# A one-core decoder layer: the last quarter in two halves, all engine orders rewritten, some buffers cleared earlier, and 8 of 32 softmax units exponentiated straight from PSUM

## The chip, the cores and the metric

The kernel runs on one core of a Trainium2 chip. The metric is the device time of one execution in microseconds (us). Its engines are TensorE (PE), VectorE (DVE), ScalarE (ACT), GpSimd (POOL) and SyncE (SP, which here only issues DMAs). Each works through its own list of instructions in order; the lists meet only in semaphores.

## The reference

32 sequences of 64 tokens with 128 features pass one decoder layer. Everything is float32.

```
aiv = x @ W_aiv                              # 128 -> 3 x 1024
a = sigmoid(a_proj + decay_bias); i = sigmoid(i_proj)
signal = sqrt(max(1 - a*a, 1e-8)) * (i * v)  # then a linear recurrence along the 64 tokens
x1 = layernorm(x + states @ W_mix + b_mix)
x2 = layernorm(x1 + mask * (attention(x1, ctx, ctx) @ Wp.T + bp))   # 16 heads of width 8, masked keys
out = layernorm(x2 + shared_expert(x2) + top-2 of 8 experts(x2))    # weights sqrt(softplus(logit)), experts with silu
```

## The kernel before

The 2048 tokens are 16 tiles of 128 tokens (two sequences to a tile) and 4 groups of 4 tiles (512 tokens). For each group `g` and each of 8 blocks of 128 recurrent channels `ct`, TensorE makes three projections of 128x512 (`project_a`, `project_i`, `project_v`, line 473), ScalarE the two sigmoids (`gate_a` L986, `gate_i` L995), a square (L1005) and a square root (L1011), GpSimd clamps the gate (`clamp`, L336), and VectorE does five passes: a scan of the gate (`decay`, L1491), `gate_input` (L1482), `root_input` (L1500), `limit` (L1509) and a scan of the state (`state`, L1516). `mix` (L492) multiplies the states by `W_mix`.

Attention of a group has 8 softmax units of 8 heads each, 128x512 scores in one PSUM bank. For a unit `U`, `score_max` (L1527) takes the maximum of each head, `shift` (L1537, VectorE) subtracts it on the way from PSUM to the buffer `prob` (4 buffers in turn), `exps` (L1017, ScalarE) exponentiates 128x512 in place, `turn_probs` (L542) transposes it, `probs_copied` (L1024) copies it back and `values` (L556) multiplies by the values. `attend` (L1550, L1554) divides by the sums. Then follow, once for a group: `turn_attn`, `attn_copied` (L1043), `out_proj` (L578), `residual2` (L1590) with the statistics of the norm, `inverse_root` on GpSimd (L343, L346), `normalise` (L1061, 4 instructions), `turn_x2` (L586), `x2_copied` (L1048), `logits` (L595), five `hidden` products (L607), the routing (`route_*`), `silu` (L1086), `turn_cf`, `combine_copied` (L1055), `spread_cf` (L623), `weigh` (L1679), `experts_out` (L644), `residual3` (L1599), a norm, and `store`.

Every engine's order over all groups is a list written out by hand at the end of its block; on TensorE each entry names the event after which its PSUM bank is free (`after=`), and the banks stand in a table `BANKS`. The recurrence of group `g` runs beside the attention of group `g-1` and the experts of the group before that. ScalarE's list holds explicit loads of function tables (`table(...)`), 61 of them.

At the start GpSimd makes constants and then does four clamps, `spaces()` and the other clamps; `spaces()` clears `kexp` (two buffers of 128x2048) and `v2` (two of 128x1152). `kexp` is later filled with the keys by 128 small DMAs, which wait for the clearing. The weights `W_aiv` come in four DMAs of 384 KB, two channel blocks each. VectorE has `stage_b_constants` (L1464 to L1469, and a split of the bias `bp` into three parts, L1454 to L1459) near the start of its list; `split_b2` does the same split of another bias later.

Of the kernel before, what the change touches and what calls it, by code (L numbers as in the profile page):

```python
# [20 lines left out]
def decoder_layer(nc, x, ctx_in, mask, w_aiv, decay_bias, w_mix, b_mix, wp, bp, routing_w,  # L21
# [31 lines left out]
    with ExitStack() as stack:  # L53
# [3 lines left out]
        def sem(name):  # L57
# [92 lines left out]
        waiv_in = [sem(f"waiv_in{n}") for n in range(4)]  # L150
# [50 lines left out]
            "prep": "0370354333210",  # L201
            "za": "10076406426573406332146022227627",
            "zi": "42256127722632352177026240600306",
            "zv": "75730631716524471621057120167576",
            "mix": "0333",
            "turned": "3741",
            "x1": "1605",
            "scores": "71061645467541655441634537160476",
            "probs": "75456445067652246722272557535242",
            "values": "0213465214647164",  # L210
            "attn": "6320",
            "out": "4046",
            "x2": "5126",
            "logits": "1013",
            "hidden": "46120070772031037061",
            "cf": "2522",
            "spread": "0762217434134570",
            "y": "1073",
# [5 lines left out]
        parts = MT + 2  # L224

# [3 lines left out]
        def _(sp):  # L229
# [4 lines left out]
            for n in range(4):  # L234
                cols = slice(n * REC // 4, (n + 1) * REC // 4)
                sp.dma_start(waiv_sb[:, :, cols], w3[:, :, cols]).then_inc(waiv_in[n], 16)
# [42 lines left out]
            def store(g):  # L279
                sp.wait_ge(xn_made[3], (g + 1) * TG)  # L280
                sp.dma_start(out_t[:, g * TG:(g + 1) * TG, :], r3[:, :, :]).then_inc(out_done, 16)
# [13 lines left out]
            sp.wait_ge(out_done, 16 * GROUPS)  # L295

        @block.gpsimd
        def _(pool):
# [39 lines left out]
            def inverse_root(n, g):  # L338

                pool.wait_ge(dev_made[n], 2 * g + 1)  # L340
                if g:
                    pool.wait_ge(xn_made[n], g * TG)
                nc.gpsimd.tensor_tensor(rstd[n][:, :], ve[n][:, :], minus_half[:, :], ALU.pow).then_inc(root_made[n], 1)  # L343
                pool.wait_ge(root_made[n], g + 1)
                pool.wait_ge(dev_made[n], 2 * g + 2)
                nc.gpsimd.tensor_tensor(drop[n][:, :], less[n][:, :], rstd[n][:, :], ALU.mult).then_inc(rstd_made[n], 1)  # L346
# [18 lines left out]
            def spaces():  # L365
                for n in range(2):
                    nc.gpsimd.memset(kexp[n][:, :, :, :], 0.0).then_inc(kexp_cleared, 1)
                for n in range(2):
                    step(nc.gpsimd.memset(v2[n][:, :, :, :], 0.0))
                    step(nc.gpsimd.memset(v2[n][0:S, :, :, DK:VC], 1.0))  # L370
                    last = nc.gpsimd.memset(v2[n][S:P, :, :, VC + DK:2 * VC], 1.0)
                    if n == 0:
                        step(last)
                last.then_inc(v2_cleared, 1)
                pool.wait_ge(v2_cleared, 1)
# [5 lines left out]
            spaces()  # L381
# [8 lines left out]
            values2(0, behind=(a_clamped, 12))  # L390
            inverse_root(1, 0)
            clamp(1, 4)
            clamp(1, 5)
            clamp(1, 6)
            clamp(1, 7)
            clamp(2, 0)
            values2(1, behind=(a_clamped, 17))
            clamp(2, 1)
            clamp(2, 2)
# [3 lines left out]
            values2(2, behind=(a_clamped, 22))  # L403
            clamp(2, 6)
            inverse_root(1, 1)
            clamp(2, 7)
            inverse_root(2, 0)
# [5 lines left out]
            inverse_root(1, 2)  # L413
            clamp(3, 5)
            clamp(3, 6)
            clamp(3, 7)
            inverse_root(2, 1)
            inverse_root(3, 0)
            inverse_root(1, 3)
            inverse_root(2, 2)  # L420
            values2(3, behind=(rstd_made[2], 3))
            inverse_root(3, 1)
            inverse_root(3, 2)
            inverse_root(2, 3)
            inverse_root(3, 3)

        @block.tensor
        def _(pe):
# [35 lines left out]

            def project(g, ct, part, what, ready, after):

                if g == 0:
                    pe.wait_ge(prep_copied, 1)
                    pe.wait_ge(waiv_in[ct // 2], 16)
                elif ct == 0:  # L470
                    pe.wait_ge(prep_copied, prep_at(f"x{g}"))
                emptied(after)
                nc.tensor.matmul(held(what, g * CT + ct)[:, :], waiv_sb[:, part, ct * P:(ct + 1) * P],  # L473
                                 xT[:, g * TOK:(g + 1) * TOK], start=True, stop=True).then_inc(ready, 1)
# [86 lines left out]
            def turn_attn(g, after=None):  # L561
                pe.wait_ge(attn_made, (g + 1) * TG)
                emptied(after)
                for t in range(TG):
                    last = nc.tensor.transpose(tile(held("attn", g), t), attn[:, t, :], ident[:, :])
                last.then_inc(attn_turned, 1)

            def out_proj(g, after=None):

                if g == 0:  # L570
# [3 lines left out]
                nc.tensor.matmul(held("out", g)[:, :], three[:, :], bp_bf[:, None, :].to_broadcast([ROWS, TG, D]),  # L574
                                 start=True, stop=False, skip_group_check=True)
                pe.wait_ge(attnT_made, g + 1)
                for t in range(TG):
# [1418 lines left out]
```

## Time and profile before

| | |
|---|---|
| median of 3 runs | 306.73 us (305.71 to 309.19) |
| profiled execution | 306.72 us, span of its instructions 304.9 us |
| mean granted TensorE clock | 0.967 of full speed |
| busy, share of the span | PE 84%, DVE 83%, ACT 77%, POOL 22% |

The span runs from the first instruction to the last; the time has 1.8 us more around it. An engine is busy while an instruction of it runs; starts of back-to-back instructions can lie closer together than their durations. DMA engines are nearly idle after the first 25 us.

### The profile page before, as it was taken

The numbers are of one execution on the slowest core, as the hardware profiler recorded it, in microseconds if no ns is written. First come the engines' busy times: TensorE is split into PE (matmuls) and PEld (weight loads), VectorE is DVE, ScalarE is ACT, GpSimd is POOL, SyncE is SP. The second block draws the span as 40 slices with busy tenths as digits, with TensorE's granted clock in tenths as the row PEclk, the third lists the DMA queues.
The fourth block names the chain that finished last, engine by engine and source line by source line (L and its number), as shares of the span: only waits on it lengthen the run. The fifth ranks groups of instructions, "written<-read, shape, count | busy, mean of one in ns | idle before, by whom it ended". The sixth has DMA issues, their size and how long they took to land.

```text
span 304.9 us, 4830 instructions
## 1 busy us (share of the span) xinstructions
PE 255.8 (84%) x1474; PEld 132.7 (44%) x1474; DVE 252.8 (83%) x577; ACT 236.2 (77%) x367; POOL 68.0 (22%) x88
## 2 busy tenths in 40 slices
PE   3999868997899999879699799967979899993990
PEld 1443224333344455333334265525546736681470
DVE  2399999999999998998988788998899798743532
ACT  4499689859999998898948998999884467932732
POOL 5287210653513004530000020050000150003001
PEclk9999999999999999999969999999999999997697
DMA  6999000000000000000000000000001000010101
GB/s 192 291 225 196 25 1 2 10 12 12 6 13 4 9 12 0 0 2 8 11 5 12 2 4 0 2 10 11 14 2 37 0 1 3 2 34 0 35 2 34
DMA packets 18533, 9.48 MB, mean 31 GB/s; under 512 B 2757, under 2 KB 18508, under 8 KB 18508
## 3 DMA queue, kind: packets, MB, share of 16 engines
q1 hardware_dynamic: 18448, 9.16, 13.3%
q8 instruction: 12, 0.20, 0.3%
q14 instruction: 13, 0.11, 0.1%
q10 hardware_dynamic: 60, 0.02, 0.0%
HBM read 7.07 MB, written 1.05 MB: 27 GB/s over the span
## 4 chain that ended last, share of the span: by engine, by line
ACT 32%; PE 30%; DVE 18%; issue 15%; POOL 2%; DMA 2%; ACTq 0%; DVEq 0%; SPq 0%; POOLq 0%
PE bank L473 7%; PE bank L644 4%; PE bank L607 4%; ACT r L1061 4%; PE bank L492 3%; PE bank L556 3%; ACT probT L1024 3%; ACT prob L1017 3%; DVE h_buf L1516 2%; ACT q_buf L1005 2%; ACT hs L1086 2%; DVE h_buf L1491 2%; PE bank L530 2%; ACT iv_buf L995 2%; DVE q_buf L1500 2%
## 5 line engine op out<-in xcount | busy, mean ns | idle before, releaser
L473 PE MATMUL bank<-xT,waiv_sb 128*128 128x512 f32 x192 | 97.2, 622 | 11.0 <-DVE iv_buf L1482 4.2
L473 PEld LDWEIGHTS bank<-xT,waiv_sb 128*128 128x128 f32 x192 | 34.0, 194 | 51.9 <-issue 31.2
L336 POOL TENSOR_SCALAR a_buf<-a_buf 128x512 f32<-128x512 f32 x32 | 28.9, 903 | 102.0 <-ACT a_buf L986 100.6
L1491 DVE TENSOR_TENSOR_SCAN h_buf<-a_buf,restart 128x520 f32<-128x520 f32 x32 | 40.4, 1262 | 9.2 <-POOL a_buf L336 9.1
L1516 DVE TENSOR_TENSOR_SCAN h_buf<-a_buf,q_buf 128x520 f32<-128x520 f32 x32 | 40.3, 1261 | 0.1
L343 POOL TENSOR_TENSOR rstd<-ve,minus_half 128x4 f32<-128x4 f32 x12 | 15.6, 1300 | 106.3 <-DVE less L1571 106.0
L492 PE MATMUL bank<-h_buf,wmix_sb 128*128 128x512 f32 x64 | 32.7, 602 | 0.0
L1061 ACT ACTIVATE r<-r,drop,rstd 128x128 f32<-128x128 f32 x48 | 19.7, 481 | 15.5 <-POOL drop L346 15.5
L986 ACT ACTIVATE a_buf<-bank,vec 128x512 f32<-128x512 f32 x32 | 21.8, 687 | 9.3 <-PE bank L473 7.1
L607 PE MATMUL bank<-attnT,w_sb 128*128 128x512 f32 (+1 forms) x40 | 23.7, 694 | 2.4 <-ACT attnT L1048 2.0
L556 PEld LDWEIGHTS bank<-v,probT 128*64 128x64 f32 x512 | 18.0, 140 | 16.5 <-issue 11.4
L556 PE MATMUL bank<-v,probT 128*64 128x18 f32 x512 | 20.8, 215 | 4.4 <-ACT probT L1024 1.8
L542 PE MATMUL bank<-ident,prob 128*128 128x128 f32 x128 | 20.3, 284 | 4.3 <-ACT prob L1017 2.1
L1509 DVE SCALAR_TENSOR_TENSOR q_buf<-h_buf,q_buf 128x520 f32<-128x520 f32 x32 | 23.7, 743 | 0.0
L1500 DVE SCALAR_TENSOR_TENSOR q_buf<-q_buf,iv_buf 128x512 f32<-128x512 f32 x32 | 23.4, 736 | 0.0
L1482 DVE TENSOR_TENSOR iv_buf<-bank,iv_buf 128x512 f32<-128x512 f32 x32 | 21.6, 678 | 1.8 <-PE bank L473 1.8
L1527 DVE TENSOR_REDUCE smax<-bank 128x8 f32<-128x512 f32 x32 | 21.4, 680 | 1.9 <-PE bank L530 1.9
L1537 DVE TENSOR_TENSOR prob<-bank,smax 128x512 f32<-128x512 f32 x32 | 21.9, 686 | 1.3 <-PE bank L542 0.9
L995 ACT ACTIVATE iv_buf<-bank 128x512 f32<-128x512 f32 x32 | 18.9, 597 | 4.3 <-PE bank L473 4.2
L1024 ACT ACTIVATE probT<-bank 128x512 f32<-128x512 f32 x32 | 18.7, 587 | 4.2 <-PE bank L542 2.3
L1017 ACT ACTIVATE prob<-prob 128x512 f32<-128x512 f32 x32 | 19.5, 624 | 3.1 <-DVE prob L1537 2.9
L542 PEld LDWEIGHTS bank<-ident,prob 128*128 128x128 f32 x128 | 14.6, 143 | 16.4 <-issue 8.7
(202 smaller groups left out, 420.6 us busy)
## 6 DMA issues: line engine op xcount, KB each, us to landing
ctx_key<-in_ctx_dram SPq DMA_DIRECT2D x2, 1024.0 KB, 13.7
kexp<-cT SPq DMA_DIRECT2D x128, 8.0 KB
waiv_sb<-in_L_attn_W_aiv_dram SPq DMA_DIRECT2D x4, 384.0 KB, 5.8
x_nat<-in_x_dram SPq DMA_DIRECT2D x4, 256.0 KB, 7.0
ctx_nat<-in_ctx_dram SPq DMA_DIRECT2D x4, 256.0 KB, 4.0
out_dram<-r SPq DMA_DIRECT2D x4, 256.0 KB, 2.3
wmix_sb<-in_L_attn_W_mix_dram SPq DMA_DIRECT2D x1, 512.0 KB, 6.9
w_sb<-in_L_ffn_rW_dram SPq DMA_DIRECT2D x2, 256.0 KB
```

The source lines that it names most:

```text
L336: nc.gpsimd.tensor_scalar(seqs(a_buf, ct), seqs(a_buf, ct), 1.0, TINY, ALU.min, ALU.max).then_inc(a_clamped, 1)
L473: nc.tensor.matmul(held(what, g * CT + ct)[:, :], waiv_sb[:, part, ct * P:(ct + 1) * P], xT[:, g * TOK:(g + 1) * TOK], start=True, stop=Tr ...
L492: nc.tensor.matmul(held("mix", g)[:, :], wmix_sb[:, ct, :], seqs(h_buf, ct), start=(ct == 0), stop=(ct == CT - 1)).then_inc(mix_done, 1)
L542: last = nc.tensor.transpose(tile(held("probs", U), p), tile(prob[u % PB], p), ident[:, :])
L556: last = nc.tensor.matmul(held("values", T)[b * S:(b + 1) * S, pair * 2 * VC:(pair + 1) * 2 * VC], probT[u % 2][:, p * P + b * S:p * P + ( ...
L607: nc.tensor.matmul(held("hidden", g * (MT + 1) + m)[0:width, :], w1_sb[:, m * P:m * P + width], x2T[:, :], start=True, stop=True).then_inc ...
L1017: nc.scalar.activation(prob[u % PB][:, :], prob[u % PB][:, :], ACT.Exp).then_inc(exp_made, 1)
L1024: nc.scalar.activation(probT[u % 2][:, :], held("probs", U)[:, :], ACT.Copy).then_inc(prob_copied, 1)
L1061: nc.scalar.activation(r[:, t, :], r[:, t, :], ACT.Identity, bias=drop[n][:, t:t + 1], scale=rstd[n][:, t:t + 1]).then_inc(xn_made[n], 1)
L1491: nc.vector.tensor_tensor_scan(h_buf[:, ct, :], a_buf[:, ct, :], restart[:, :], 0.0, ALU.mult, ALU.add).then_inc(g_made, 1)
L1500: nc.vector.scalar_tensor_tensor(seqs(q_buf, qn), seqs(q_buf, qn), CLAMP, toks(iv_buf[:, qn, :]), ALU.max, ALU.mult).then_inc(sig_made, 1)
L1516: nc.vector.tensor_tensor_scan(h_buf[:, ct, :], a_buf[:, ct, :], q_buf[:, n % RING, :], 0.0, ALU.mult, ALU.add).then_inc(h_made, 1)
```

## The change

1. The last group is cut in two chunks of two tiles from `turn_attn` on: `CHUNKS` lists five chunks, the first three being whole groups. Attention output, second norm, routing, experts, third norm and store run over chunks, on half the columns for the last two. The recurrence, the first norm and the softmax stay by groups.
2. For the units 2, 5, 8, 11, 14, 17, 20 and 23 there is no `shift`: `score_max` gives the negated maximum, and `exps_biased` on ScalarE reads the scores from PSUM, one instruction of 128x64 per head with the negated maximum as bias. ScalarE now waits itself for the maximum and for the transposes of the unit four before.
3. `kexp` is cleared by VectorE after its first constants, and `v2` by GpSimd before its first clamp.
4. `W_aiv` comes in five DMAs, the first two of one channel block each.
5. All lists are written anew, with the table of banks; ScalarE's has 52 table loads, 41 of them (before: 55) ahead of `mix_copied(3)`. TensorE has one group of four transposes without use (`warm_up`).

```diff
+        WAIV_PARTS = ((0, 1), (1, 2), (2, 4), (4, 6), (6, 8))
...
+        BIASED = (2, 5, 8, 11, 14, 17, 20, 23)
+        CHUNKS = ((0, 4), (4, 4), (8, 4), (12, 2), (14, 2))
...
-            def inverse_root(n, g):
+            def inverse_root(n, i, first, wide, before):
...
-            def spaces():
-                for n in range(2):
-                    nc.gpsimd.memset(kexp[n][:, :, :, :], 0.0).then_inc(kexp_cleared, 1)
-                for n in range(2):
-                    step(nc.gpsimd.memset(v2[n][:, :, :, :], 0.0))
...
+            for n in range(2):
+                step(nc.gpsimd.memset(v2[n][:, :, :, :], 0.0))
...
             clamp(0, 3)
-            spaces()
             clamp(0, 4)
...
+            for n in range(2):
+                nc.vector.memset(kexp[n][:, :, :, :], 0.0).then_inc(kexp_cleared, 1)
...
+            def warm_up(n, to, after=None):
...
+                for t in range(TG):
+                    nc.tensor.transpose(tile(bank[to], t), ident[:, :], ident[:, :])
...
+            def exps_biased(g, u):
+                U = g * UNITS + u
+                act.wait_ge(max_made, U + 1)
+                act.wait_ge(prep_copied, prep_at("rw"))
+                if U >= PB:
+                    act.wait_ge(prob_turned, U - PB + 1)
+                for h in range(HH):
+                    at = slice(h * S, (h + 1) * S)
+                    last = nc.scalar.activation(prob[u % PB][:, at], held("scores", U)[:, at], ACT.Exp, bias=smax[:, u, h:h + 1])
+                last.then_inc(exp_made, 1)
...
-                nc.vector.tensor_reduce(smax[:, u, :], s3(held("scores", U)[:, :]), AXX, ALU.max).then_inc(max_made, 1)
+                nc.vector.tensor_reduce(smax[:, u, :], s3(held("scores", U)[:, :]), AXX, ALU.max,
+                                        negate=U in BIASED).then_inc(max_made, 1)
```

TensorE's end, from `turn_probs(3, 4)` on (before, the experts of group 2 were mixed in between and all of group 3 followed `values(3, 7)`):

```diff
+            turn_probs(3, 4, after=(silu_made, 15))
+            out_proj(3, after=(shifted, 24))
...
+            values(3, 7)
+            turn_attn(4, after=(prob_copied, 29))
+            turn_x2(3, after=(attn_made, 15))
+            out_proj(4, after=(prob_copied, 31))
+            hidden(3, 0, after=(x2T_made, 4))
+            logits(3, after=(prob_copied, 30))
+            turn_x2(4, after=(res_made[2], 4))
...
+            experts_out(3, 5)
+            turn_cf(4, after=(hw_made, 15))
...
+            experts_out(4, 5)
```

ScalarE's end, from the copy of the last attention output on:

```diff
+            attn_copied(4)
+            x2_copied(3)
+            table("silu_and_others")
+            silu(3, 0)
+            table("natural_log_exp_and_others")
+            route_exp(3)
+            normalise2(4)
+            route_ln(3)
+            table("sqrt_and_others")
+            route_sqrt(3)
+            table("silu_and_others")
+            silu(3, 1)
+            x2_copied(4)
+            silu(3, 2)
+            combine_copied(3)
+            silu(3, 3)
+            silu(3, 4)
+            table("natural_log_exp_and_others")
+            route_exp(4)
+            normalise3(2)
+            route_ln(4)
+            table("sqrt_and_others")
+            route_sqrt(4)
+            table("silu_and_others")
+            silu(4, 0)
+            silu(4, 1)
+            combine_copied(4)
+            silu(4, 2)
+            silu(4, 3)
+            silu(4, 4)
+            normalise3(3)
+            normalise3(4)
```

## Rows read from the trace of the kernel before

**Rows 1.** The page: busy us, share of the span, instructions of each engine.
```profile
PE 255.8 (84%) x1474; PEld 132.7 (44%) x1474; DVE 252.8 (83%) x577; ACT 236.2 (77%) x367; POOL 68.0 (22%) x88
```
**Rows 2.** The page: the chain that ended last, share of the span by engine.
```profile
ACT 32%; PE 30%; DVE 18%; issue 15%; POOL 2%; DMA 2%; ACTq 0%; DVEq 0%; SPq 0%; POOLq 0%
```
**Rows 3.** Busy time by stretch; the line of columns stands first.
```profile
core 0: us, PE busy (x) PEld busy (x) DVE busy (x) ACT busy (x) POOL busy (x), PEclk, DMA share, GB/s
12.40:62.20 49.80, 42.48 (x113) 17.86 (x112) 49.26 (x60) 42.78 (x67) 20.39 (x21) 1.00 0.45 88
62.20:110.00 47.80, 44.15 (x219) 19.20 (x218) 47.03 (x72) 44.00 (x65) 15.04 (x14) 1.00 0.05 10
110.00:233.90 123.90, 107.13 (x716) 56.53 (x715) 111.89 (x262) 106.95 (x160) 18.41 (x22) 0.97 0.04 8
233.90:272.00 38.10, 36.26 (x331) 23.93 (x330) 28.74 (x102) 24.90 (x45) 5.69 (x8) 1.00 0.03 8
272.00:304.90 32.90, 18.71 (x91) 12.06 (x89) 13.62 (x72) 12.65 (x25) 3.61 (x6) 0.79 0.06 17
```
**Rows 4.** Groups by line and shape, ScalarE and `shift`: busy us, mean ns | idle before.
```profile
L1537 DVE TENSOR_TENSOR prob<-bank,smax 128x512 f32<-128x512 f32 x32 | 21.9, 686 | 1.3 <-PE bank L542 0.9
L986 ACT ACTIVATE a_buf<-bank,vec 128x512 f32<-128x512 f32 x32 | 21.8, 687 | 9.3 <-PE bank L473 7.1 <-DVE h_buf L1516 2.1
L1024 ACT ACTIVATE probT<-bank 128x512 f32<-128x512 f32 x32 | 18.7, 587 | 4.2 <-PE bank L542 2.3 <-PE bank L556 1.9
L975 ACT ACTIVATE wpT<-bank 128x128 f32<-128x128 f32 x1 | 0.3, 285 | 0.0
```
**Rows 5.** Timeline of ScalarE near the end: start us, us, instruction.
```profile
264.20 1.15 ACT L1017 ACTIVATE prob<-prob 128x512 f32<-128x512 f32 x2
...
285.74 1.28 ACT L1411 ACT_TABLE_LOAD   x1
287.04 0.23 ACT L1076 ACTIVATE rt<-rt 128x32 f32<-128x32 f32 x1
...
300.56 1.65 ACT L1061 ACTIVATE r<-r,drop,rstd 128x128 f32<-128x128 f32 x4 [8.50 <-POOL drop L346]
```
**Rows 6.** Timeline of the start: first product, first scan, the clearing.
```profile
6.42 2.05 PE L473 MATMUL bank<-xT,waiv_sb 128*128 128x512 f32 x2 [1.73 <-DMA waiv_sb<-in_L_attn_W_aiv_dram]
...
12.40 1.24 DVE L1491 TENSOR_TENSOR_SCAN h_buf<-a_buf,restart 128x520 f32<-128x520 f32 x1 [9.14 <-POOL a_buf L336]
...
17.96 4.10 POOL L367 MEMSET kexp<- 128x2048 f32 x2
18.38 1.88 DVE L1466 CAST iota_f<-iota_i 128x32 f32<-128x32 int32 x1
...
25.11 0.21 POOL L371 MEMSET v<- 64x64 f32 x1
```
**Rows 7.** VectorE's three-part splits by line: ns min/median/max, first and last start.
```profile
L1454 DVE CAST b_part<-bp_rows x3: 225/720/1790, 20.4 to 23.6; 81x128 bf16<-81x128 f32 x3
L1454 DVE CAST b_part<-b_rows x3: 213/222/223, 172.2 to 173.3; 81x128 bf16<-81x128 f32 x3
```
**Rows 8.** Timeline of the end: last scan, last attend and what follows.
```profile
232.62 1.24 DVE L1516 TENSOR_TENSOR_SCAN h_buf<-a_buf,q_buf 128x520 f32<-128x520 f32 x1
...
271.63 0.35 DVE L1554 SCALAR_TENSOR_TENSOR attn<-bank,vec,rden 128x128 f32<-128x128 f32 x1
...
272.85 0.60 ACT L1043 ACTIVATE attnT<-bank 128x512 f32<-128x512 f32 x1 [2.87 <-PE bank L565]
...
283.72 5.77 PE L607 MATMUL bank<-attnT,w_sb 128*128 128x512 f32 x8 [0.38 <-DVE lg L1607]
...
293.20 3.84 PE L644 MATMUL bank<-w_sb,ctx_nat 128*128 128x128 f32 x32
...
299.25 1.01 POOL L343 TENSOR_TENSOR rstd<-ve,minus_half 128x4 f32<-128x4 f32 x1 [20.67 <-DVE less L1571]
...
302.23 0.37 SPq L281 DMA_DIRECT2D out_dram<-r  x1
```

## The prediction before the run

> **What bounds the kernel now.** I read the page first: three engines are busy 77% to 84% of the span [rows 1], so no single one is the bound over the whole run, and the chain that ended last is shared between ScalarE (32%), TensorE (30%) and VectorE (18%) [rows 2]. Then I cut the run where the limit changes [rows 3], by the marks of [rows 6, 8]. From 12.4 to 62.2 us VectorE works 49.26 of 49.8 us: it is the bound. From 62.2 to 233.9, where the last scan of a state ends (232.62 + 1.24), VectorE works 158.9 of 171.7 us, TensorE 151.3 and ScalarE 151.0: all near full, so a saving on one of them counts only as far as the others follow. From 233.9 to 272.0, the last group's attention beside the experts of group 2, TensorE works 36.3 of 38.1 us and the others under 29. The last 32.9 us are a chain of single steps: no engine is busy more than 57%, and TensorE's granted clock averages 0.79, so it falls from 2.4 to 1.2 GHz for a part of it. I price the change in three parts: up to the last scan, the 38 us of the last attention, and the end.
>
> **ScalarE before the last scan.** A table load lasts 1.28 us and the next instruction starts 1.30 us after the load did [rows 5]; say 1.29. 55 loads stand ahead of `mix_copied(3)` before and 41 after: 14 x 1.29 = 18.1 us gone. The Trainium skill, page "ScalarE: Activation LUTs", section "What ACT_TABLE_LOAD costs", puts a switch of tables at about 2.66 us with a drain behind the load, which would make it 37 us; the rows show no such drain, and the sum goes by them.
>
> Against that stand the eight biased units. A 128x512 exponential costs ScalarE 1.15 - 0.62 = 0.53 us when another follows [rows 5]. No row shows an exponential of 128x64 with a bias. A copy from PSUM takes 587 ns for 512 columns and 285 for 128 [rows 4], 0.79 ns a column, so 64 columns would take 235 ns; a bias per partition adds 100 ns (687 against 587, same shape) [rows 4]; consecutive instructions overlap by about 0.09 us (four norm instructions of 0.48 us in 1.65 us are 0.39 us apart) [rows 5]. That makes 0.235 us each, 1.9 us a unit. Below, with the bias for nothing, it is 0.135 each, 1.1 a unit; above, 0.39 each as the norm's instructions, 3.1 a unit. I take 1.9, because the gate is the nearest row with a bias from PSUM. Eight units add 8 x (1.9 - 0.53) = 11.0 us (4.6 to 20.6), all ahead of the last scan. ScalarE's net there is -7.1 us (-13.5 to +2.5).
>
> **VectorE before the last scan.** Eight `shift`s of 0.69 us vanish [rows 4]; with the overlap of neighbours about 0.62 each, 5.0 us. The other saving lies in `stage_b_constants`. GpSimd clears `kexp` and `v2` from 17.96 to 25.3 us while VectorE, from 18.38 to about 25.6, does small casts: the first lasts 1.88 us for 32 columns [rows 6], and the split of `bp` has casts of up to 1.79 us where the same cast in the later split takes 0.22 [rows 7]. The three casts alone took 2.7 us against 0.66; with the others of this stretch I put the excess at 4 us. VectorE was the bound there. After the change the clearing is over before this, but clamps run beside the casts, so 2 to 4.5 us come back; I take 4. The clearing of `kexp` on VectorE, at GpSimd's 4.1 us if no faster [rows 6], falls into the 9.1 us that VectorE idles before its first scan at 12.4; `v2` on GpSimd (about 3 us) ends before the first clamp. If the two slow each other, the first clamp is up to 1 us late. So VectorE has 9 us less (7 to 10).
>
> ScalarE's own new waits: for the maximum (ahead of which VectorE did the same wait for TensorE's scores) and for the transposes of four units before. `shift` had that second wait, and sat idle only 1.3 us over 32 instructions, 0.9 of it for the transposes [rows 4]. What now queues behind it are ScalarE's gates; I cost it at nothing, at most 1 us.
>
> **The first weights.** The first product waits 1.73 us for a 384 KB load and starts at 6.42 [rows 6]. With half of it first, 0.5 to 1 us is gained for the first scan. SP issues one DMA more ahead of the other inputs, which are needed many microseconds later, so that costs nothing.
>
> **Sum up to the last scan.** Neither engine can run ahead of the other, so I let the smaller saving, ScalarE's 7.1 us, govern, and leave the rest (2 us of VectorE, 0.7 of the load) as room. TensorE's work is unchanged. GpSimd's lists shift (`values2(2)` and `(3)` at other places) but it is busy 22% [rows 1]. Last scan: 233.9 - 7.1 = 226.8.
>
> **The last attention.** Here TensorE is the bound. Counting its list from `mix(3,7)` to `values(3,7)`, the new one has more in it: a part of the experts of group 1 and one of group 2 (3.84 us for four parts [rows 8], so 0.96 each), half a `turn_attn` and half an `out_proj`, together about 2.6 us. They were done elsewhere before, and a part of them fills pauses (1.8 us here): +1.5 us (0 to +2.6), 39.6 us. The last `attend` ends at 266.4 instead of 272.0.
>
> **The end.** Before, from the end of the last `attend` (271.98) to 304.9: 32.9 us [rows 8]. After, only two tiles are left to begin, and the chunk before is on its way; ScalarE's list becomes the chain, since it alternates between both. Turning and copying the attention took until 272.85 + 0.60, 1.5 us for four tiles [rows 8]: 0.7 for two. Then ScalarE works through seven table loads (9.0 us), six norm instructions at 0.39 (2.3), six small routing ones at 0.22 (1.3), five copies and ten `silu` of half width (about 0.3 and 0.4 each, from 587 and 687 ns less the overlap and 256 columns at 0.79 ns: 5.5): 18.1 us, plus about 0.7 where it waits for a norm or the routing on VectorE: 19.5 us after the last `attend`. Then come the experts of two tiles (half of 3.84 and of a part more: 2.4), residual and statistics (from 297.04 to 299.25 for four tiles, so 1.2 for two), GpSimd 1.3, two norm instructions 0.9, and the store 2.7 [rows 5, 8]: 28.0 us, so -4.9. Here lies a cost that the halving brings: four of these seven loads would not be there with one pass. The product `hidden` ran 0.72 us an instruction (5.77 / 8) [rows 8] in this stretch of lower clock; if the last experts still run at such a rate, 1.5 us more. If the store or the norm of the chunk before overlap better, 1.5 less. Range -3.4 to -6.4.
>
> **Total.** 304.9 - 7.1 + 1.5 - 4.9 = 294.4, plus 1.8 around the span: 296.2. The profiled execution took 306.72 and the median is 306.73, so nothing is to be rescaled. I say 296.
>
> **Rivals.**
> (a) The saved work turns into waits. The chain holds 15% "issue" and hands over from engine to engine [rows 2]; a new order can be worse balanced, and nothing in this trace shows how well the new one fits. If the first part gains nothing: 306.7 + 1.5 - 4.9 = 303.3. Against it: VectorE's 49 us at full load and the casts beside the clearing are a cost that no order hides [rows 3, 6].
> (b) The end is not shorter, because ScalarE's extra loads and small pieces eat what the halves give (4 x 1.29 = 5.2 us is the size of the gain): 306.7 - 7.1 + 1.5 = 301.1. For it: ScalarE worked 12.65 of 32.9 us [rows 3], after about 22.
> (c) Slower: the small exponentials cost far more than the bias rows say, say 0.48 us each without overlap, as one norm instruction lasts. A unit takes 3.84 us, eight add 26.5, ScalarE gets 8.4 us more before the last scan and bounds it: 306.7 + 8.4 + 1.5 - 4.9 = 311.7. It decides from about 0.40 us an instruction on, where the total is back at 306.7 (8 x (8 x 0.40 - 0.53) = 21.4, less 18.1, is 3.3, against 1.5 - 4.9 = -3.4). For it: the copy's 587 and 285 ns show a fixed part of 185 ns that eight pieces pay eight times [rows 4]. The Trainium skill, page "VectorE: DVE Perf Modes", section "The TRN2 errata — SBUF-src ops pay a fixed extra latency per instruction", asks for tiles of 512 elements or more for that reason, which speaks against cutting one instruction of 512 into eight of 64. Against it: back-to-back instructions here overlap [rows 5].
> (d) The early clearing only moves the collision: VectorE's `kexp` and GpSimd's `v2` delay the first clamp, and clamps slow the casts just as the clearing did. Then VectorE saves 4 to 5 us, and the total is 306.7 - 4.5 + 1.5 - 4.9 = 298.8, inside the forecast's own range.
>
> **How the numbers follow.** The forecast with (d): 0.65; its own range is 290 (both first-part savings in full, the short end, no extra in the last attention) to 301. (a): 0.16, somewhat over half of it below the line of 1%. (b): 0.08. (c): 0.08. Something else in the new order that costs more than the gains: 0.03. One per cent (3.1 us) is about what runs of this kernel that spread from 305.7 to 309.2 can tell from no change. Faster by over 1%, below 303.7: 0.65 + 0.08 + 0.06 = 0.79; within it: 0.12; slower: 0.09. The range reaches from 290 to 305: over the forecast's own range, (a), (b), and the dearest price of the biased units that I allowed (306.7 + 2.5 + 1.5 - 4.9 = 305.8) but for its last microsecond.
>
> **What would show it.** Right: table loads 53 in all at 1.28 us; `exps_biased` at 0.3 us each, less than 0.25 apart; the casts of `stage_b_constants` near 0.25 us and over by about 22; the last scan of a state at 225 to 229; 27 to 30 us from the last `attend` to the end. Wrong: the last scan still near 234 with ScalarE and VectorE both idle more than before (a); the biased units over 3 us (c); more than 32 us after the last `attend` (b); a first scan later than 12.4 or casts still over 1 us (d).

## The result and the profile after

The changed kernel takes 289.54 us (median of 4 runs, 286.35 to 290.03); the kernel before takes 306.67 us beside it (4 runs, 305.71 to 309.19). The ratio is 0.9408, 95% interval 0.932 to 0.9495: 17.1 us faster, and just below the range of the prediction. Runs over 1.5% above the fastest of the same kernel are left out of the times compared here and below: two of the four runs of e12, five of the ten of e10, the profiled execution of e8 and some of the kernel before.

The page of the changed kernel (289.63 us in this execution, span 287.8, mean granted clock 0.960), busy time by engine and the chain that ended last, as [rows 1, 2] for before:

```profile
PE 257.3 (89%) x1493; PEld 137.1 (48%) x1493; DVE 251.1 (87%) x600; ACT 235.7 (82%) x425; POOL 64.9 (23%) x90
...
PE 43%; DVE 29%; ACT 14%; issue 10%; DMA 1%; POOL 1%; DVEq 0%; ACTq 0%; POOLq 0%
```

Over the whole span the three busy engines work within 2 us as long as before, in 17 us less; ScalarE's part of the chain fell from 32% to 14%, VectorE's rose from 18% to 29%. Where it went, by the stretches of [rows 3]; the second column is the length, then busy us (instructions) of PE, weight load, DVE, ACT and POOL, and the clock:

```profile
core 0: us, PE busy (x) PEld busy (x) DVE busy (x) ACT busy (x) POOL busy (x), PEclk, DMA share, GB/s
...
11.64:62.20 50.56, 46.78 (x129) 20.34 (x128) 48.37 (x64) 46.52 (x74) 11.04 (x14) 1.00 0.45 94
62.20:110.00 47.80, 44.59 (x261) 20.36 (x259) 47.62 (x80) 43.43 (x79) 16.28 (x16) 1.00 0.03 7
110.00:214.80 104.80, 98.92 (x655) 51.17 (x655) 102.25 (x239) 94.99 (x182) 21.54 (x23) 0.98 0.03 6
214.80:255.00 40.20, 37.28 (x345) 25.40 (x345) 32.59 (x123) 26.15 (x48) 5.30 (x9) 1.00 0.05 14
255.00:287.80 32.80, 22.68 (x99) 16.74 (x99) 14.46 (x82) 20.08 (x39) 2.98 (x8) 0.71 0.06 17
```

The last scan of a state ends at 214.8 instead of 233.9: this part carries the whole gain, 19.1 us of it. Between the first and the last scan VectorE was busy 208.2 of 221.5 us before (the three rows of [rows 3] added up) and is busy 198.2 of 203.2 now: 10 us less work and 8 us less idle time. (Over the whole span VectorE's work falls by 1.7 us only: the clearing of `kexp` adds 3.5 ahead of the first scan, and 3.9 more lie in the last attention, for the halves and for steps that stood elsewhere.) The last attention takes 40.2 us instead of 38.1. And the end, which was to be shorter by 4.9 us, is as long as before, 32.8 against 32.9 us, though ScalarE works through it at 20.08 us instead of 12.65; the clock in it fell from a mean of 0.79 to 0.71.

Two details of the first part. A biased unit in ScalarE's timeline (start, us, instruction), and its group of instructions over the run (busy, mean ns of one | idle before):

```profile
76.28 1.73 ACT L1078 ACTIVATE prob<-bank,smax 128x64 f32<-128x64 f32 x8
77.85 0.65 ACT L1086 ACTIVATE probT<-bank 128x512 f32<-128x512 f32 x1
```
```profile
L1078 ACT ACTIVATE prob<-bank,smax 128x64 f32<-128x64 f32 x64 | 13.9, 330 | 0.0
```

330 ns each, but the next engine step starts 1.57 us after the first of eight: 0.20 us apart, so a unit costs 1.57 us. And the start, as [rows 6, 7] (VectorE and GpSimd):

```profile
5.76 1.76 DVE L1518 MEMSET kexp<- 128x2048 f32 x1 [0.38 <-issue]
11.64 1.24 DVE L1568 TENSOR_TENSOR_SCAN h_buf<-a_buf,restart 128x520 f32<-128x520 f32 x1 [4.12 <-POOL a_buf L352]
...
20.67 0.16 DVE L1543 CAST iota_f<-iota_i 128x32 f32<-128x32 int32 x1
...
21.42 0.66 DVE L1531 CAST b_part<-bp_rows 81x128 bf16<-81x128 f32 x1
...
22.44 0.22 DVE L1531 CAST b_part<-bp_rows 81x128 bf16<-81x128 f32 x1
...
24.32 1.24 DVE L1568 TENSOR_TENSOR_SCAN h_buf<-a_buf,restart 128x520 f32<-128x520 f32 x1
```

The cast that took 1.88 us beside GpSimd's clearing takes 0.16 without it. The clearing itself costs VectorE 1.76 us a buffer, and is over long before the first scan.

### The profile page after: what moved, and what is told of

It reads as the page before. It is cut to its first block, busy times and chain, and to the rows that moved or that the text cites. A ratio compares the mean times of both kernels' runs of the same rounds, so it can differ in the third digit from the quotient of the medians.

```text
span 287.8 us, 4993 instructions
## 1 busy us (share of the span) xinstructions
PE 257.3 (89%) x1493; PEld 137.1 (48%) x1493; DVE 251.1 (87%) x600; ACT 235.7 (82%) x425; POOL 64.9 (23%) x90
## 4 chain that ended last, share of the span: by engine, by line
PE 43%; DVE 29%; ACT 14%; issue 10%; DMA 1%; POOL 1%; DVEq 0%; ACTq 0%; POOLq 0%
PE bank L502 9%; PE bank L674 8%; DVE h_buf L1568 6%; DVE h_buf L1593 5%; PE bank L521 5%; PE bank L637 5%; PE bank L571 4%; PE bank L585 4%; DVE q_buf L1577 3%; DVE q_buf L1586 3%; PE bank L559 2%; DVE iv_buf L1559 2%; ACT a_buf L1037 1%; DVE smax L1604 1%; PE bank L553 1%
## 5 line engine op out<-in xcount | busy, mean ns | idle before, releaser
L360 POOL TENSOR_TENSOR rstd<-ve,minus_half 128x4 f32<-128x4 f32 (+1 forms) x14 | 15.5, 1107 | 133.0 <-DVE less L1650 133.0
L1568 DVE TENSOR_TENSOR_SCAN h_buf<-a_buf,restart 128x520 f32<-128x520 f32 x32 | 41.3, 1290 | 4.2 <-POOL a_buf L352 4.1
L521 PE MATMUL bank<-h_buf,wmix_sb 128*128 128x512 f32 x64 | 33.8, 615 | 3.5 <-DVE h_buf L1593 3.1
L637 PE MATMUL bank<-attnT,w_sb 128*128 128x512 f32 (+3 forms) x50 | 25.8, 619 | 0.1
L585 PEld LDWEIGHTS bank<-v,probT 128*64 128x64 f32 x512 | 17.2, 137 | 14.4 <-issue 11.2
L1586 DVE SCALAR_TENSOR_TENSOR q_buf<-h_buf,q_buf 128x520 f32<-128x520 f32 x32 | 23.0, 720 | 0.0
L571 PE MATMUL bank<-ident,prob 128*128 128x128 f32 x128 | 19.4, 279 | 2.9 <-ACT prob L1068 1.0
L585 PE MATMUL bank<-v,probT 128*64 128x18 f32 x512 | 20.0, 213 | 0.8 <-DVE prob L1615 0.6
L1056 ACT ACTIVATE q_buf<-a_buf 128x512 f32<-128x512 f32 x32 | 20.0, 628 | 0.7 <-DVE h_buf L1593 0.4
L1062 ACT ACTIVATE q_buf<-q_buf 128x512 f32<-128x512 f32 x32 | 19.2, 623 | 0.2
```

Source lines behind the costliest of these rows:

```text
L521: nc.tensor.matmul(held("mix", g)[:, :], wmix_sb[:, ct, :], seqs(h_buf, ct), start=(ct == 0), stop=(ct == CT - 1)).then_inc(mix_done, 1)
L571: last = nc.tensor.transpose(tile(held("probs", U), p), tile(prob[u % PB], p), ident[:, :])
L585: last = nc.tensor.matmul(held("values", T)[b * S:(b + 1) * S, pair * 2 * VC:(pair + 1) * 2 * VC], probT[u % 2][:, p * P + b * S:p * P + ( ...
L637: nc.tensor.matmul(held("hidden", c * (MT + 1) + m)[0:width, 0:CHUNKS[c][1] * P], w1_sb[:, m * P:m * P + width], x2T[:, cols(c)], start=Tr ...
L1568: nc.vector.tensor_tensor_scan(h_buf[:, ct, :], a_buf[:, ct, :], restart[:, :], 0.0, ALU.mult, ALU.add).then_inc(g_made, 1)
L1586: nc.vector.scalar_tensor_tensor(q_buf[:, qn, :], h_buf[:, ct, :], 1.0, q_buf[:, qn, :], ALU.min, ALU.mult).then_inc(u_made, 1)
```

## The experiments

Two questions stood open: why the first part gave 19 us where 7.1 were forecast, and why the end gave nothing. For the first part, theory V says that VectorE sets the pace, so that its saving counts in full; the rival S is the prediction's rule, that the smaller saving (ScalarE's) governs. For the end, theory C is TensorE's clock, the rival L the loads and small pieces on ScalarE (the prediction's rival (b)). All kernels ran in three or more rounds beside the kernel before, whose median was 306.5 to 308.1 us on the chips used; the ratios are to the kernel before. Times of one kernel differ by 3 to 4 us from run to run, and go with the mean granted clock: the changed kernel took 286.35 us at 0.968 and 290.03 at 0.948. Differences of 2 us between medians are therefore not told apart from chance unless the ranges lie apart.

**e1_clear.** Orders and end of before; only the clearing is moved (`spaces()` is left with `v2` alone).

```diff
+            spaces()
             clamp(0, 0)
...
             clamp(0, 3)
-            spaces()
...
+            for n in range(2):
+                nc.vector.memset(kexp[n][:, :, :, :], 0.0).then_inc(kexp_cleared, 1)
```

> The old orders, and only the clearing moved: kexp on VectorE after its first constants, v2 on GpSimd before its first clamp. Theory V (VectorE sets the pace up to the last scan of a state): the 4 us that the casts of stage_b_constants lost beside the clearing come back whole, 302 to 303 us. Theory S (ScalarE sets it, its table loads above all): at most 1.5 us come back, 305 to 307.

Measured 302.22 us (301.65 to 305.12), 0.9843 [0.9762, 0.9923]. VectorE is busy 203.9 instead of 208.2 us up to the last scan, which ends 3.5 us earlier (230.4). So the 4 us that the prediction read off the casts are there, and they reach the end even without anything saved on ScalarE: that speaks for V.

**e2_biased.** Orders of before; only the biased units (12 in place of 14, which the old order does not allow).

```diff
+        BIASED = (2, 5, 8, 11, 12, 17, 20, 23)
...
-            hidden(0, 0, after=(shifted, 9))
+            hidden(0, 0, after=(exp_made, 9))
```

> The old orders, and only eight units exponentiated from PSUM on ScalarE (12 in place of 14 among them, since 14 would lock up in the old order). ScalarE gets 8 x (1.57 - 0.53) = 8 us of work more with all its 61 table loads, VectorE 5 us less. Theory V: 301 to 304 us. Theory S: 310 to 315.

Measured 337.57 us (337.03 to 337.88), 1.0971 [1.0902, 1.104]: 29 to 31 us slower, far beyond what either theory allowed. The scores' bank is now free only after the late exponential instead of after the shift, and the old list hands it on at once. TensorE's timeline and the table of waits (waiter, line <- releaser: us in total, times, longest) show it:

```profile
142.97 2.05 PE L609 MATMUL bank<-attnT,w_sb 128*128 128x512 f32 x2 [6.19 <-ACT prob L1029]
```
```profile
DVE iv_buf L1495 <- PE bank L475: 20.2, 6, 7.4
...
PE bank L609 <- ACT prob L1029: 6.2, 1, 6.2
PE bank L526 <- ACT prob L1029: 5.6, 1, 5.6
...
PE bank L558 <- ACT prob L1029: 5.2, 1, 5.2
...
PE bank L475 <- ACT prob L1029: 2.5, 1, 2.5
```

The `hidden(0, 0)` of the diff stands 6.19 us until `exps_biased` (L1029) of unit 8 is through; behind it in TensorE's list the projections stand too, and VectorE's `gate_input` waits for those six times, up to 7.4 us. The four waits shown for these exponentials come to 19.5 us of TensorE. For ScalarE the profile lists no idle time ahead of any of the 64, so its own new waits are not where the time goes. TensorE's clock was lower as well:

```profile
140.00:170.00 30.00, 20.82 (x93) 10.53 (x94) 15.41 (x49) 20.55 (x45) 1.14 (x2) 0.68 0.03 5
```

Its mean was 0.89 in these 30 us before, and from the first to the last scan it is 0.90 against 0.98 before, with TensorE busy 205.9 instead of 193.8 us.

**e12_pieces.** To part these waits from the work: orders of before, shifts kept, but the exponentials of eight units cut in eight pieces, in place.

```diff
+            def exps_pieces(g, u):
...
+                for h in range(HH):
+                    at = slice(h * S, (h + 1) * S)
+                    last = nc.scalar.activation(prob[u % PB][:, at], prob[u % PB][:, at], ACT.Exp)
+                last.then_inc(exp_made, 1)
```

> The kernel before, shifts on VectorE and all waits as they were, but the exponentials of the eight units of the earlier run in the old order cut in eight of 128x64 each, in place. ScalarE gets about 8 us of work, the PSUM banks come free as before. Theory H (the 29 us of that run came from banks held until the late exponential, not from ScalarE's work): 307 to 313. Rival (ScalarE's work in an order made for less): 325 or more.

Measured 311.05 and 311.78 us beside 306.8: 4 to 5 us for pieces that lasted

```profile
L1024 ACT ACTIVATE prob<-prob 128x64 f32<-128x64 f32 x64 | 10.1, 242 | 0.4 <-DVE prob L1545 0.3
```

so ScalarE's work is not free in the old order, but some 25 of e2's 30 us are not this work. They come with the banks held longer, by the waits shown for e2, and with the lower clock beside them; how much is which was not told apart.

**e3_edits.** Orders and end of before with all three edits of the first part: clearing, first weights, biased units (the diffs of e1 and e2, and `WAIV_PARTS`).

> The old orders with all three edits that need no new order: early clearing, first weights in smaller parts, eight biased units. Whole end, 61 table loads. Theory V: the edits add up, 4 + 5 + 0.7, 296 to 299 us, and the new orders are worth the other 7 to 10 us. Theory S: 304 or more, and the new orders with 14 table loads fewer carry nearly all of the 17 us.

Measured 332.14 us (331.71 to 332.49), 1.0796 [1.0728, 1.0863]. The clearing and the weights give 5.4 us against e2, the rest stays. The edits pay only with orders made for them.

**e5_shifts.** The changed kernel with `shift` in all units (and with it the banks' events; the exponentials of the eight units are whole again).

```diff
-        BIASED = (2, 5, 8, 11, 14, 17, 20, 23)
+        BIASED = ()
```

> The changed kernel with a shift on VectorE and one exponential on ScalarE for every unit again; lists else as changed. VectorE gets 8 x 0.62 = 5.0 us of work back, ScalarE loses 8 x (1.57 - 0.53) = 8.3 us. Theory V (VectorE sets the pace up to the last scan in the new order): 5 us slower, 293.5 to 295.5. Theory S (ScalarE sets it): 283 to 288.

**e6_loads.** The changed kernel with 14 more table loads, each ahead of one that is there (the first is shown).

```diff
+            table("exp_and_others")
             table("sqrt_and_others")
             gate_sqrt(0, 0)
```

> The changed kernel with 14 table loads that nothing needs, spread evenly over ScalarE's list ahead of the last mix copy, each right in front of a load that stood there: 18 us of ScalarE's time, as many loads as the change took away there. Theory V with slack on ScalarE: at most 5 us slower, 290 to 295. Theory S: 10 to 18 us slower, 300 to 308.

**e8_late.** The changed kernel with both clearings late on GpSimd, as before.

```diff
             clamp(0, 3)
+            for n in range(2):
+                nc.gpsimd.memset(kexp[n][:, :, :, :], 0.0).then_inc(kexp_cleared, 1)
+            for n in range(2):
+                step(nc.gpsimd.memset(v2[n][:, :, :, :], 0.0))
...
-            for n in range(2):
-                nc.vector.memset(kexp[n][:, :, :, :], 0.0).then_inc(kexp_cleared, 1)
```

> The changed kernel with kexp and v2 cleared by GpSimd behind its fourth clamp, as before the change. If the casts lose their 4 us beside the clearing again and VectorE sets the pace: 293 to 295. If the new order absorbs it: 289 to 291.

**e13_work_back.** These three together: the work of before in the new orders.

> The changed kernel with its orders and its end, but with the work of the kernel before put back in the first part: shift on VectorE in all 32 units, 14 table loads more (without use, ahead of mix_copied(3)), the clearing late on GpSimd. One by one these cost 5.5, 7.4 and 2.5 to 3.4 us. If the three savings make the whole of the first part and add up, the last scan ends at 229 to 233 and the time is 303 to 307. If the orders written anew save by themselves (VectorE's idle time 13.3 to 5.0 us), so that one saving covers what the other gives back, the last scan ends at 220 to 226, VectorE stays idle under 10 us, and the time is 294 to 300. The prediction's rule (the smaller saving governs) asks for the time of the kernel before in this part, 306, as ScalarE has all its work back but the biased units, which are gone.

| kernel | us (range) | ratio [95%] | over 289.54 |
|---|---|---|---|
| e5_shifts | 295.02 (293.57 to 295.63) | 0.9584 [0.9507, 0.966] | 5.5 |
| e6_loads | 296.92 (296.0 to 300.11) | 0.9645 [0.9568, 0.9722] | 7.4 |
| e8_late | 291.95 (291.22 to 293.85) | 0.9506 [0.9426, 0.9586] | 2.4 |
| e13_work_back | 303.89 (300.38 to 304.02) | 0.9872 [0.9796, 0.9947] | 14.4 |

The stretch from the first to the last scan in e5, e6 and e13:

```profile
11.30:220.24 208.94, 191.36 (x1038) 92.40 (x1036) 202.90 (x389) 176.42 (x277) 49.52 (x51) 0.98 0.14 27
```
```profile
11.10:225.94 214.84, 194.15 (x1037) 95.27 (x1035) 199.25 (x381) 200.43 (x346) 50.39 (x51) 0.97 0.13 27
```
```profile
11.60:228.24 216.64, 192.10 (x1038) 92.37 (x1036) 207.10 (x389) 193.62 (x291) 58.05 (x59) 0.98 0.13 26
```

e5: ScalarE has 8.5 us less to do than in the changed kernel (176.4 against 184.9) and the last scan still comes 5.5 us later, because VectorE has 4.7 us more. That is V, and it contradicts S. e6: 15.5 us more on ScalarE bring VectorE 10.6 us of further idle time (214.84 - 199.25 = 15.6 against 5.0; this execution was the longest of the four, 300.11): the loads were not hidden either. So e6 lies between the two theories: by the medians 7.4 of the loads' 18.1 us end in the total, 41%, and between runs of about the same mean clock (300.11 us at 0.950, the changed kernel 290.03 at 0.948) 10.1, 56%. e8 lies between its two expectations. One by one the three give 15.3 us by the medians, together 14.4: they add up, nearly, as far as the spread of the runs can tell. So some 14 of the 17.1 us are the three savings (14.2 of 18.2 by the ratios), and 3 to 4 are left for the orders themselves, the first weights and the halves, which were not told apart. VectorE's idle time agrees: 13.3 us before, 9.5 in e13 (its shortest execution, 300.38), 5.0 after. So does its work: 207.1 us in e13 for 208.2 before, so 1 of the 10 us less is only work that the new lists do later.

**e4_whole.** The changed kernel with the last group whole from `turn_attn` on, as before. The four transposes of `warm_up` go with the halves.

```diff
-        CHUNKS = ((0, 4), (4, 4), (8, 4), (12, 2), (14, 2))
+        CHUNKS = ((0, 4), (4, 4), (8, 4), (12, 4))
```

> The changed kernel with the last group's end whole again, as before the change, behind the new orders. If halving shortens the end as predicted (4.9 us), 294 to 295 us. If it gives nothing, because the end runs at the lower TensorE clock and pays five more table loads, 288.5 to 291.

Measured 290.09 us (290.03 to 290.25), 0.943 [0.9372, 0.9489]: as run, the halves with the transposes are worth 0.5 us, which the changed kernel's own spread (286.35 to 290.03) covers. Beside e11 below, which has the halves without the transposes (287.27), they are worth 2.8 us; the intervals of the two ratios overlap.

**e7_warm.** The changed kernel with 21 bf16 products of 128x512 whose results nobody reads, 9 between the last `values` and 12 between TensorE's steps of the end (six are shown).

```diff
+            def fill(k, to, after=None):
+                emptied(after)
+                for _ in range(k):
+                    nc.tensor.matmul(bank[to][:, :], ident_bf[:, :], key_bias[:, 0:8, :], start=True, stop=True)
...
             logits(3, after=(prob_copied, 30))
+            fill(6, 7)
             turn_x2(4, after=(res_made[2], 4))
```

> The changed kernel with 21 products without use (128x512 of bf16) on TensorE between the last values products and in the pauses behind them, into banks that are free. If the lower TensorE clock after the last attend is what took the gain of the halves (the last experts took 4.26 us where full clock gives about 2.2; the hidden products 0.43 in place of 0.22 each), the granted clock in the last 33 us rises from 0.71 to over 0.9 and the time falls by 3 to 5 us, to 284.5 to 287. If the steps of VectorE, GpSimd and ScalarE set the end: 288.5 to 290.5 whatever the clock.

Measured 284.16 us (283.9 to 284.85), 0.9245 [0.9176, 0.9314]: 5.4 us better than the change, and the best of all kernels here but for e14, which it equals. Four stretches of the end in the changed kernel, columns as above, and its last experts:

```profile
255.00:258.00 3.00, 2.96 (x11) 2.54 (x12) 0.54 (x2) 2.11 (x4) 0.31 (x2) 0.50 0.00 0
...
264.00:267.00 3.00, 3.00 (x9) 1.59 (x10) 0.00 (x0) 2.40 (x8) 0.00 (x0) 0.50 0.02 5
267.00:270.00 3.00, 3.00 (x13) 2.48 (x14) 2.20 (x17) 2.84 (x6) 0.00 (x0) 0.50 0.00 0
...
279.00:282.00 3.00, 3.00 (x15) 2.80 (x14) 0.00 (x0) 0.13 (x1) 0.00 (x0) 0.51 0.15 44
```
```profile
278.41 3.68 PE L674 MATMUL bank<-w_sb,ctx_nat 128*128 128x128 f32 x16
```

and in e7_warm:

```profile
255.00:258.00 3.00, 2.85 (x19) 2.07 (x19) 1.25 (x6) 2.34 (x4) 0.00 (x0) 1.00 0.00 0
...
264.00:267.00 3.00, 3.00 (x20) 2.33 (x20) 1.38 (x10) 2.97 (x8) 0.00 (x0) 1.00 0.02 5
```
```profile
274.60 2.05 PE L679 MATMUL bank<-w_sb,ctx_nat 128*128 128x128 f32 x16
```

In the changed kernel TensorE is at 1.2 GHz in stretches in which it is busy throughout, and the last 16 products take 3.68 us; at 2.4 GHz they take 2.05, and the end falls from 32.8 to 27.3 us. That is C; against L, all of ScalarE's loads and small pieces are in e7 too. The profiled execution of e13 has the end of the changed kernel, transposes included, and there the clock was higher by itself:

```profile
268.45:298.60 30.15, 20.39 (x99) 14.79 (x99) 14.39 (x82) 19.95 (x39) 2.96 (x8) 0.75 0.06 18
```

So the same end lasts 30.2 or 32.8 us, depending on the execution.

**e9_whole_warm.** e4 with 27 such products.

```diff
             out_proj(3, after=(prob_copied, 31))
+            fill(16, 7)
             turn_x2(3, after=(attn_made, 15))
```

> The changed kernel with the end whole, as in the run before with that edit, and with 27 products without use that keep TensorE working from the last values products to the last hidden ones. Theory C (the lower clock took the gain of the halves): whole at full clock 287 to 289, the halves at full clock (284.2) are then worth 3 to 5 us. Rival (the halves are worth nothing at any clock): 284 to 285.5.

Measured 289.27 us (288.94 to 289.82), 0.9446 [0.9383, 0.951]. That is just outside what C asked for and far from the rival. The whole end gains only 0.8 us, and beside e7 the halves are now worth 5.1 us. A part of that is still the clock: here it fell all the same, and six `hidden` products ran at the lower level.

```profile
265.00:270.00 5.00, 5.00 (x9) 2.42 (x10) 3.65 (x29) 3.86 (x9) 0.00 (x0) 0.50 0.19 54
```

Those six took 5.15 us, 0.86 each; the next two took 0.51 each, so at that rate 2.1 us less: with its clock kept the whole end would, by this estimate, lose to the halves by 3 us, not 5.

**e10_before_warm.** The kernel before with 18 such products in its end (16 behind `out_proj(3)`, 2 behind `hidden(3, 0)`).

> The kernel before with 18 such products between its last out_proj and its fourth hidden product. Theory C: the whole end loses less to the clock than the halved one, since the hidden products run beside the routing and the last experts ran at full clock already: 1 to 3 us faster than before. Rival (the clock costs both ends the same): 4 to 6 us faster.

Measured 307.06 us (304.6 to 307.76; 308.47 over all ten runs) where the kernel before had 306.75: no gain, which neither theory had expected. The ratio, 1.0079 [1.0038, 1.0119], says no gain either. In the profiled execution the mean clock of the end was 0.85 (0.79 before), and the end lasted 33.4 us: the clock was 0.89 from 275 to 280 us and 0.50 from 280 to 285, where the `hidden` products ran.

**e11_no_warm_up** and **e14_warm_only.** The four transposes without use that the change itself brings are left out, once from the changed kernel and once from e7.

```diff
-            warm_up(0, 6, after=(silu_made, 18))
```

> The changed kernel without its own four transposes without use. They run while TensorE is busy at the lower clock already, so their removal gives back at most their own 0.9 us: 288.5 to 290. If they help the clock: over 291.

> The changed kernel with the 21 products of 128x512 without use in the end, and without its own four transposes without use. If the transposes cost 2.3 us because they wait and run in a stretch of lower clock, they cost under 0.8 here, where the clock is full: 283.3 to 284.2. If they cost by their place in TensorE's list whatever the clock, about 282 (281.5 to 282.8).

Measured 287.27 us (286.97 to 287.59), 0.938 [0.9319, 0.9442], for e11, below both expectations, and 284.78 us (284.31 to 285.12), 0.9249 [0.9177, 0.932], for e14, above both. So it isn't shown that the transposes cost anything. By the medians e11 gains 2.3 us, but its runs lie inside the changed kernel's range (286.35 to 290.03), whose fastest run had about the same mean clock as e11's (0.968 and 0.967). Between the profiled executions 1.2 of the 2.4 us lie ahead of the end of the last `attend`, where no transposes have run yet; and e11's end, 31.6 us, lies between the 30.2 and 32.8 of the same end with them. At full clock they cost nothing (e14 is 0.6 slower than e7). They stand in the stretch of lower clock, take 1.06 us of TensorE there and do not raise it.

## Why the prediction was wrong, step by step

Forecast 296.0, measured 289.54. By the profiled executions, the parts:

| part | forecast | measured |
|---|---|---|
| up to the last scan | -7.1 | -19.1 |
| last attention | +1.5 | +2.1 |
| the end | -4.9 | -0.1 |

The two large errors have opposite signs: 12.0 us too little in the first part, 4.8 too much in the end. That the total came so near the range is luck.

**The step that failed is "the smaller saving, ScalarE's 7.1, govern".** The reason given for it, that neither engine can run ahead of the other, would hold without idle time. Before, VectorE idled 13 us of 221 in this part and ScalarE 28: VectorE was the tighter one, its work counted in full (e1, e5), and ScalarE's counted in part (e6: 41% to 56%). A sum nearer to the runs adds the savings: e5 and e8 give 7.9 us for the prediction's 9 us of VectorE, e6 gives 7.4 for its 18.1 us of loads. That comes to 15.3, where the two nets gave 7.1 (or 9 with VectorE governing). The lower edge of the range has the same fault: 290 is 306.7 less about 10 and less 6.4, so it lets the savings run side by side, and 7.1 and 9 added would have put it at about 284. The costs of the pieces were read well: VectorE's busy time fell by 10 us (9 forecast); a biased unit costs 1.57 us (1.9 taken, range 1.1 to 3.1). What such a unit costs the total could not be had from the pieces: nothing in the new orders (e5), 30 us in the old ones (e2), of which I had allowed 1 us ("at most") for ScalarE's new waits and none for the bank that stays occupied. The prediction asked who queues behind ScalarE's wait, not who queues for the bank. Three slips in its figures change nothing: 0.235 + 0.100 - 0.09 is 0.245 us an instruction and 2.0 a unit, not 0.235 and 1.9; half of the 2.2 us of residual and statistics is 1.1, not 1.2; and the table loads are 52, not 53.

A table load is 1.28 us long and the next instruction follows 1.29 us behind its start, in e6 even where two loads follow each other:

```profile
108.12 1.28 ACT L1302 ACT_TABLE_LOAD   x1
109.41 1.28 ACT L1303 ACT_TABLE_LOAD   x1
110.70 0.63 ACT L1062 ACTIVATE q_buf<-q_buf 128x512 f32<-128x512 f32 x1
```

The Trainium skill, page "ScalarE: Activation LUTs", section "What ACT_TABLE_LOAD costs", has about 2.66 us for a switch with its drain; these rows show no drain, and the prediction was right to go by them.

**The second step that failed is a size: the end, -4.9.** Its structure was right. In e7, where the clock stays up, the end takes 27.3 us against 28.0 forecast; the last `silu` ends 18.6 us after the last `attend` (19.5 forecast), the last products 3.0 later (2.4). In the changed kernel these two are 22.3 and 4.85, and the remaining 5.7 us are the same. The clock term, "if the last experts still run at such a rate, 1.5 us more", was the mis-sized one: it was 5.5 us in these two executions (32.8 - 27.3). I gave the lower clock to the last experts alone, but ScalarE's `silu` waits for `hidden` products, so a slow TensorE delays ScalarE's list too. Rival (b) came out by its result (end not shorter) and not by its reason: ScalarE's further loads are in e7 as well (five of them, where the prediction counted four: two stood behind the last `attend` before, seven now).

Right were the last attention (+2.1), where TensorE's busy time rose from 36.3 to 37.3 us, and the early clearing: rival (d) did not happen, the casts are at 0.16 to 0.66 us, the first clamp starts at 10.93 and the first scan 0.8 us sooner. Rival (a), no gain in the first part, was the opposite of what came. Rival (c) had its price wrong (0.20 us an instruction where it decided from 0.40). The Trainium skill, page "VectorE: DVE Perf Modes", section "The TRN2 errata — SBUF-src ops pay a fixed extra latency per instruction", asks for tiles of 512 elements or more, for instructions of VectorE and ScalarE that read SBUF. The biased exponentials read PSUM and so are no test of that; the pieces of e12 read SBUF, and there the trace agrees: eight of 64 columns hold ScalarE for 1.18 us, where one of 512 takes 0.53.

```profile
80.39 1.28 ACT L1024 ACTIVATE prob<-prob 128x64 f32<-128x64 f32 x8 [0.33 <-DVE prob L1545]
81.57 0.61 ACT L1005 ACTIVATE q_buf<-a_buf 128x512 f32<-128x512 f32 x1
```

In the changed kernel the fixed part of small instructions is paid as well (1.57 us a unit), and the shift that is gone from the tighter engine outweighs it.

## What to carry to other kernels

Do not let the smaller of two engines' savings govern a stretch: ask which engine idles less there and count its saving in full, and the other's in part (here 41% to 56%; the trace of before did not give the share); undo each edit alone and all together to see whether they add. An edit that frees a buffer later (here a PSUM bank, held until a late exponential) is priced by who waits for that buffer in the order written out, not by its own duration: nearly the same edit (seven of eight units) cost 30 us in one order and gained 5 in another. In a tail of small products read the granted clock in short windows and price every product in it at the lower level, and what waits for these products too; a few wide products in the pauses held the clock in e7 and e14 and did not in e9 and e10, and why is open.

## What the runs showed of the hardware

TensorE's clock in the changed kernel fell between 254 and 255 us:

```profile
253.00:254.00 1.00, 0.71 (x26) 0.61 (x23) 0.62 (x4) 0.60 (x1) 0.74 (x2) 1.00 0.00 0
254.00:255.00 1.00, 0.30 (x11) 0.20 (x8) 0.61 (x2) 0.82 (x2) 1.00 (x2) 0.82 0.00 0
255.00:256.00 1.00, 0.96 (x5) 0.85 (x5) 0.00 (x0) 0.29 (x2) 0.31 (x2) 0.50 0.00 0
```

Ahead of the fall it ran the last `values`, products of 18 columns, and then waited 0.75 us for `attend`. It was at 1.2 GHz through 264 to 270 us, where TensorE was busy 6.00 of 6.00 us, so being busy did not bring it back for that long; and it was at 0.99 in 258 to 261, where TensorE was busy 0.71 of 3 us. In e11, after the same `values` and the same wait of 0.75 us, it did not fall there:

```profile
256.00:259.00 3.00, 0.34 (x4) 0.27 (x3) 2.68 (x21) 2.96 (x6) 0.89 (x2) 1.00 0.00 0
```

In e7, with 9 of the wide products between the last `values` and 12 in the end, it was at 1.00 up to 279 us. How the fall is decided was not settled by these runs; that the lower clock cost the 5.4 us is what e7 shows.

GpSimd's clearing slows VectorE's small casts by many times their own length: 1.88 us against 0.16 for 128x32, 1.79 against 0.22 to 0.66 for 81x128 [rows 6, 7]. In e8, where the clearing is late on GpSimd again, the long casts are back:

```profile
20.25 1.88 DVE L1542 CAST iota_f<-iota_i 128x32 f32<-128x32 int32 x1
...
22.23 1.79 DVE L1530 CAST b_part<-bp_rows 81x128 bf16<-81x128 f32 x1
```
